# GpSimd waits for the last indicator of the first attention before it splits weights and makes the masks' table

**Trace summary.** One profiled execution on the slowest core, in us unless ns is written; L12 is line 12 of the kernel. 1 busy time (PEld: TensorE's weight loads), 2 busy tenths in 40 slices (PEclk: granted clock), 3 DMA queues, 4 the chain that ended last, 5 costly groups with the idle time before them and its releaser, 6 DMA issues.

```text
span 947.5 us, 15244 instructions
## 1 busy us (share of the span) xinstructions
PE 884.8 (93%) x5290; PEld 606.2 (64%) x5290; DVE 633.7 (67%) x901; ACT 515.1 (54%) x899; POOL 322.6 (34%) x275
## 2 busy tenths in 40 slices
PE   6989998989999899799999999998999999879998
PEld 3444544557777476588888558785775478646665
DVE  4576666278896566578877556655997588345654
ACT  5565675555664455365565534445666266535654
POOL 5302003025551435346553002241771043405551
PEclk9799998799999999899999998999999999979999
DMA  7000001001101000201101000010101000101100
GB/s 274 2 1 2 2 1 52 1 1 50 50 18 49 1 1 2 67 34 33 66 0 34 0 1 2 1 35 1 50 17 45 0 2 1 45 1 45 45 0 22
DMA packets 7114, 24.96 MB, mean 26 GB/s; under 512 B 1424, under 2 KB 1808, under 8 KB 6800
## 3 DMA queue, kind: packets, MB, share of 16 engines
q1 hardware_dynamic: 7056, 24.19, 7.6%
HBM read 23.66 MB, written 0.52 MB: 26 GB/s over the span
## 4 chain that ended last, share of the span: by engine, by line
PE 76%; DVE 14%; ACT 5%; issue 3%; DVEq 1%; DMA 0%; POOL 0%; ACTq 0%; SPq 0%
PE ps L958 8%; PE ps L960 8%; PE ps L959 8%; PE ps L978 4%; PE ps L980 4%; PE ps L979 4%; PE ps L516 3%; PE ps L975 3%; DVE ib L1792 3%; PE ps L498 3%; PE ps L468 2%; PE ps L567 2%; PE ps L705 2%; PE ps L546 2%; PE ps L866 1%
## 5 line engine op out<-in xcount | busy, mean ns | idle before, releaser
L2070 DVE TENSOR_TENSOR hl<-hb,hh 128x512 fp32r<-128x512 f32 x176 | 175.3, 996 | 15.2 <-ACT hh L1396 14.7
L958 PE MATMUL ps<-xh,Wh 128*128 128x512 f32 x352 | 166.3, 472 | 11.2 <-DVE hb L2054 6.6
L960 PE MATMUL ps<-xh,Wl 128*128 128x512 f32 x352 | 139.6, 397 | 0.0
L959 PE MATMUL ps<-xl,Wh 128*128 128x512 f32 x352 | 139.1, 395 | 0.0
L1376 ACT ACTIVATE gs<-ps 128x512 f32<-128x512 f32 x112 | 66.8, 599 | 91.0 <-PE ps L960 91.0
L1538 POOL CAST Wh<-W 128x512 fp32r<-128x512 f32 (+2 forms) x64 | 47.4, 741 | 201.8 <-PE ps L960 119.5
L2054 DVE TENSOR_TENSOR hb<-ps,gs 128x512 f32<-128x512 f32 x112 | 77.1, 688 | 41.9 <-ACT gs L1376 40.0
L1396 ACT ACTIVATE hh<-hb 128x512 fp32r<-128x512 f32 x160 | 99.8, 623 | 4.0 <-DVE hb L2054 2.8
L1548 POOL TENSOR_TENSOR x<-x,tt 128x512 f32<-128x512 f32 x56 | 78.2, 1397 | 61.8 <-DVE tt L2085 31.9
L1456 POOL TENSOR_TENSOR pw<-pw,col 128x1232 f32<-128x1232 f32 (+1 forms) x16 | 41.4, 2587 | 158.1 <-DVE col L1708 158.1
L1540 POOL TENSOR_TENSOR Wl<-W,Wh 128x512 fp32r<-128x512 f32 (+2 forms) x64 | 93.5, 1460 | 5.1
(11 more groups left out here) (269 smaller groups left out, 1679.7 us busy)
## 6 DMA issues: line engine op xcount, KB each, us to landing
W<-in_w SPq DMA_DIRECT2D x8, 768.0 KB, 4.3
W<-in_w SPq DMA_DIRECT2D x8, 576.0 KB, 3.8
W<-in_w SPq DMA_DIRECT2D x8, 512.0 KB, 3.3
W<-in_w SPq DMA_DIRECT2D x8, 384.0 KB, 3.0
wa<-in_wa SPq DMA_DIRECT2D x1, 2048.0 KB, 10.2
wa<-in_wa SPq DMA_DIRECT2D x1, 1024.0 KB, 12.2
x<-in_x SPq DMA_DIRECT2D x1, 512.0 KB, 3.8
wa<-in_wa SPq DMA_DIRECT2D x2, 256.0 KB, 4.3
```

Source lines behind the costliest of these rows:

```text
L958: pe.matmul(o, Wh[p][:, ws], xh[:, hs], start=True, stop=False)
L959: pe.matmul(o, Wh[p][:, ws], xl[:, hs], start=False, stop=False)
L960: m = pe.matmul(o, Wl[p][:, ws], xh[:, hs], start=False, stop=True)
L2070: v.tensor_tensor(hl[:, i % 4, :], hb[:, i % 4, :], hh[:, i % 4, :].bitcast(F32), ALU.subtract).then_inc(hl_s, 1)
```

**Old kernel.**

| | before |
|---|---|
| median of three runs | 948.67 us (946.03 to 950.93) |
| profiled execution, its own time | 949.43 us |
| its span in the profile | 947.5 us |
| TensorE busy in matmuls | 884.8 us, 93% of the span |
| VectorE busy | 633.7 us, 67% |
| GpSimd busy | 322.6 us, 34% |
| mean granted TensorE clock | 0.966 |
| chain that ended last | TensorE 76%, VectorE 14%, ScalarE 5%, issue 3%, GpSimd 0% |

**Computes.**

```python
def sparsemax(x):
    x = x - jnp.max(x, axis=-1, keepdims=True)
    zs = -jnp.sort(-x, axis=-1)
    ...
    tau = jnp.take_along_axis(cssv, k - 1, axis=-1) / k.astype(x.dtype)
    return jnp.clip(x - tau, 0.0)
...
x = x + jnp.tanh(g_xattn[0]) * _L0_xattn_ref(_layernorm(x, axis=-1), ctx_1024, ctx_1024, ...)
x = x + jnp.tanh(g_ffn[0]) * _L0_ffn_ref(_layernorm(x, axis=-1), ...)
x = x + jnp.tanh(g_xattn[1]) * _L1_xattn_ref(_layernorm(x, axis=-1), ctx_1024, ctx_1024, fside_Bx16xSxS2_0, fside_Bx16xSxS2_0, mask_BxS2_bf0, fside_SxS2_0, ...)
...
x = x + jnp.tanh(g_xattn[3]) * _L3_xattn_ref(ctx_1024, _layernorm(x, axis=-1), mask_BxS2_bk1, ...)
```

**Change tried.** For layer 0, the wait in front of the first `split_weights` asks for the indicators as well: `in_s[u]` counts the indicators that VectorE wrote, three for each batch, so `B * EVALS` is the last one of the last batch. The call of `tables()` moves from before the splits to behind the splits of the first two experts.

```diff
                 else:
                     for s in st_ps:
                         g.wait_ge(s, B)
+                    for s in in_s:
+                        g.wait_ge(s, B * EVALS)
                 for p in range(2):
                     split_weights(l, p, 0)
+                if l == 0:
+                    tables()
                 low_second_half(l)
...
             for b in range(4, B):
                 sparse_queries(b)
                 sparse_guess(b)
-            tables()
             g.wait_ge(ld_cx, 16)
```

**Effect.** The kernel now needs 0.98% less time.

| | before | after |
|---|---|---|
| median of 20 runs each | 947.44 us (940.79 to 965.59) | 940.44 us (932.00 to 956.03) |
| ratio to before, 95% interval | | 0.9902 (0.9878 to 0.9926) |
| profiled execution, its own time | 949.43 us | 946.16 us |
| its span | 947.5 us | 944.2 us |
| TensorE busy | 884.8 us | 882.2 us |

The ratio makes the kernel 1.0% faster: 0.0098 x 947.44 = 9.3 us. It compares the runs within 1.5% of the fastest of their kernel (16 of 20 before, 13 of 20 after); over all 20 runs the medians lie 7.0 us apart. The profiled execution, at 946.16 us, lies well above its median, and its trace shows a reason.

A forecast was written before the change was run, and what follows sets the result against it. Where the change acts, a serial loop of VectorE, ScalarE and TensorE was taken as the bound, then TensorE at low clock in the tail. 7.6 + 3.3 + 0.6 - 1.5 = 10 us less gave 939 us, range 935 to 946 us.

The forecast's parts named there:

- GpSimd's work stretches the indicators: Last batch and batch 3: fp32 indicators, 690 ns as a rule, take up to 2106 ns beside GpSimd's splits or table.
- the gaps in TensorE's work: Last batch: stretched indicators leave TensorE gaps, the clock falls to 1.2 GHz, the rest and the attention's tail run at half speed.
- batch 7 would look like batch 5: Last batch, first to last positive part: 22.1 us before should become like batch 5's 14.6 us, 7.6 us less.
- the tail: Attention's end after batch 7, up to about 180 us, bound by TensorE at low clock: shrinks by 3.3 us.
- the charge: Beside the attention's tail: about 9 us of splits and 5 us of table now run there, priced at 1.5 us lost.
- batch 3 would save 0.6 us: Batch 3 loses its one stretched indicator, 0.6 us less.
- The sum of 10 us: Whole kernel: 7.6 + 3.3 + 0.6 - 1.5 = 10 us less.
- The three parts: Gains claimed in batch 7, the attention's tail and batch 3: 7.6, 3.3 less 1.5, and 0.6 us.
- The prediction's way to a loss: Router and first experts: clock falls there instead for 20 us, 10 us of loss, about 950 us; slower given chance 0.04.

The follow-up runs named there:

- second trace of the changed kernel: The changed kernel run again with no edit, for a second look at its trace: 935.36 us in four runs, ratio 0.9897 to the kernel before.

**Why the prediction was right.**

The time was forecast at 939 us, 10 us less than before. It is 940.44 us: 9.3 us less by the ratio, 7.0 us by the medians of all runs. The main cause is the one forecast: the weights' splits on GpSimd no longer run beside the last batch's Newton steps, the loop of VectorE, ScalarE and TensorE that finds the sparsemax threshold. With the added wait alone, without the moved table, the kernel took 938.2 us against 946.1 us (ratio 0.9923, 0.9893 to 0.9953); with the moved table alone, 946.7 us (1.0011, 0.9979 to 1.0044).

That GpSimd's work stretches the indicators, the VectorE instructions that mark the positive scores: right. The longest was 2106 ns before and 692 ns after, and with the table alone moved it was 2107 ns again. In the trace of before, the indicator below ends at 158.35 us, and GpSimd's subtraction beside it runs from 155.99 to 157.81 us: the indicator ends only after GpSimd.

```profile
156.24 2.11 DVE L1792 TENSOR_SCALAR ib<-rf 77x1024 bf16<-77x1024 f32 x1
```

The Trainium skill, page "SBUF — State Buffer", section "Who interferes with whom", says that GpSimd's SBUF ports are a pair that VectorE shares, that a `tensor_scalar` can take that pair in its two-port modes, and that whichever issues first holds it for its whole instruction; the trace agrees with that order here. In which mode the indicator ran, no run shows, so the shared path stays a reading.

That the gaps in TensorE's work, and not the stretch alone, make the larger price: shown in the traces for the last batch, not for the whole time. The last batch took 22.1 us before. With the gaps filled by small matmuls and the indicators still stretched, it took 17.5 us at full clock; without the stretch, 14.6 us. So 2.9 us are the stretch and 4.7 us the clock, which was 0.50 in the batch's second half before. With VectorE held as long by clears and GpSimd silent, the clock fell, too, and the batch took 23.0 us. Over the seven traces the clock fell in that batch in all three where VectorE was held and TensorE had gaps, and in none of the four where VectorE was not held or the gaps were filled. The Trainium skill, page "TensorE: Matmul & The Clock Gate", section "What's actually happening", says that the clock follows how busy TensorE has been recently; the traces of this batch agree (2.57 of 4 us busy with the holds, 0.50 right behind), while beside the router the clock stayed at 1.00 in five of the seven traces, in one of them with 1.96 and 1.69 of 4 us busy.

The whole times are weaker evidence for this step. With the gaps filled the kernel took 942.4 us (0.9984, 0.9949 to 1.0019), where 0.994 was expected if the clock in this batch made the price; with VectorE held it took 944.4 us (0.9974, 0.9940 to 1.0009), where 1.000 was expected. How often the clock falls in the last batch over all runs is not known from one or two traces of each kernel, and how much of the 9.3 us comes by the clock stays open. A fit over the runs' mean clocks puts it at 4.4 of the 7.6 us that the wait alone gains on the mean.

That batch 7 would look like batch 5, 7.6 us less: right, 14.56 us in both traces of the changed kernel and in that with the wait alone.

That the tail, from the start of the last positive part to the first expert, would give 3.3 us, less 1.5 us for GpSimd's work beside it: the charge was too large. The tail went from 190.9 - 172.5 = 18.4 us to 181.1 - 165.8 = 15.3 us, 3.1 us less in place of 1.8, and took 15.3 us as well with the wait alone, where no table ran beside it. VectorE's residual, which adds the attention's output to `x`, took 0.74 us as before. The delay that shows is GpSimd's: its 384-column copy beside the residual took 1.60 us, the next such copy 0.50 us.

That batch 3 would save 0.6 us, the stretch of its one fp32 indicator: it went from 16.0 to 15.4 us, but the moved table by itself made no measurable difference to the time.

The sum of 10 us lies inside the interval of the measured gain, 7.0 to 11.6 us (1 - 0.9926 and 1 - 0.9878, times 947.44). The three parts as measured are 7.6 + 3.1 + 0.6 = 11.3 us, and the first expert of the second trace of the changed kernel starts 190.9 - 181.1 = 9.8 us earlier: that execution reached batch 3, ahead of all that the change touches, 1.6 us later (80.87 against 79.31 us). Where a fall comes elsewhere, it can cost more: in the other trace of the changed kernel it came in batches 3 and 4 and cost 43.9 - 35.6 = 8.3 us there, nearly the whole gain. The prediction's way to a loss was a fall beside the router, for 10 us. It came in the second trace, where it cost 0.1 us.

**What to carry to other kernels.**

Work moved to an idle engine is not free if it holds an engine that stands in a serial loop: look in the trace for the same instruction with two durations, and for what runs beside the long one. Price it by its consequences, too: in the traces, 3 us of stretched VectorE work cost 7.6 us in the last batch alone, since TensorE's gaps brought its clock down for the work behind. Measure a stage between two events inside it: from the first positive part of the last batch to the first expert it is 40.5 us before, 29.8 us in all three traces with the wait and nothing else that holds VectorE, and 32.8 us with the gaps filled, while the starts of that batch differ by up to 10 us between executions. Background work whose result is needed later belongs behind the last step of such a loop; in the second trace of the changed kernel the splits ended at 172.8 us, 8 us before they were needed.

**What was not expected of the hardware.**

Where the clock falls is not fixed for a kernel. The changed kernel, with the same 1.26 us indicator in batch 3, had a granted clock of 0.72 at 97 to 114 us in one execution and 1.00 in another. TensorE was busy for 1.44 and 1.73 of 2 us ahead of that fall, at 82 to 86 us, and for the same 1.44 and 1.73 of 2 us at 80 to 84 us in the trace of before, where no fall followed. Beside the router, where TensorE was busy for 1.96 and 1.69 of 4 us in the first trace of the changed kernel, the clock stayed at 1.00; in its second trace it was 0.71 and 0.86 there, and in the kernel before with small matmuls added in the last batch's gaps 0.75 and 0.50. So a gap makes a fall possible, not certain, what a fall costs depends on where it comes (0.1 us and 1.5 us beside the router, 8.3 us in batches 3 and 4), and a single trace can hide most of a gain of 9 us.
